# A mixture-of-experts block that scatters its last phase into the output tensor itself

**Trace summary.** One profiled execution on the slowest core, in us unless ns is written; L12 is line 12 of the kernel. 1 busy time (PEld: TensorE's weight loads), 2 busy tenths in 40 slices (PEclk: granted clock), 3 DMA queues, 4 the chain that ended last, 5 costly groups with the idle time before them and its releaser, 6 DMA issues. The chain is left out here.

```text
span 918.1 us, 14493 instructions
## 1 busy us (share of the span) xinstructions
PE 692.0 (75%) x4394; PEld 628.4 (68%) x4395; DVE 484.8 (53%) x1127; ACT 287.8 (31%) x643; POOL 356.0 (39%) x466
## 2 busy tenths in 40 slices
PE   1466677620579999659899999945489889999990
PEld 1356667510478989527788888724489889999990
DVE  3354545458611111156877777748267557766640
ACT  1214424410023233124233333233235424544320
POOL 2122021000034445412344443223385567676672
PEclk9666675565679999969999999976799999999995
DMA  8372092030039998249401000020363352222234
GB/s 260 78 161 46 21 296 106 0 112 4 0 103 312 304 298 247 36 143 353 155 19 35 17 17 0 14 79 0 118 140 95 61 137 37 43 43 46 44 45 112
DMA packets 78386, 94.98 MB, mean 103 GB/s; under 512 B 8480, under 2 KB 69344, under 8 KB 78176
## 3 DMA queue, kind: packets, MB, share of 16 engines
q1 hardware_dynamic: 64160, 76.80, 27.0%
q0 software_dynamic: 11536, 14.94, 9.8%
q10 hardware_dynamic: 2640, 2.62, 0.9%
HBM read 77.68 MB, written 18.56 MB: 105 GB/s over the span
## 5 line engine op out<-in xcount | busy, mean ns | idle before, releaser
L1320 PE MATMUL f_pt<-xparts,cparts 128*128 128x512 f32 x480 | 119.2, 398 | 0.0
L1857 ACT ACTIVATE nh<-npH,c_sb 128x288 f32<-128x288 f32 x128 | 64.1, 501 | 121.0 <-PE npH L1829 121.0
L1320 PEld LDWEIGHTS f_pt<-xparts,cparts 128*128 128x128 f32 x480 | 88.7, 191 | 18.5
L1775 POOL DMA_INDIRECT acc<-nyg,si x51 | 91.3, 1790 | 13.9 <-issue 13.6
L108 POOL TENSOR_TENSOR held<-ones 128x1 f32<-128x1 f32 x134 | 48.5, 362 | 109.4 <-DVE nyg L1876 53.2
L1308 POOL TENSOR_TENSOR hidl<-sums,hidh 128x512 fp32r<-128x512 f32 x40 | 52.1, 1302 | 93.3 <-ACT hidh L1362 93.3
L1827 PE MATMUL npH<-nxh,w1l 128*128 128x288 f32 x256 | 77.9, 304 | 1.6 <-DVE nxl L1869 1.6
L1838 PE MATMUL npY<-nhh,w2l 128*128 128x288 f32 x256 | 78.3, 306 | 0.0
L1840 PE MATMUL npY<-nhh,w2h 128*128 128x288 f32 x256 | 76.7, 300 | 0.0
L1839 PE MATMUL npY<-nhl,w2h 128*128 128x288 f32 x256 | 76.6, 299 | 0.0
L1829 PE MATMUL npH<-nxh,w1h 128*128 128x288 f32 x256 | 76.3, 298 | 0.0
(11 more groups left out here) (345 smaller groups left out, 1510.7 us busy)
## 6 DMA issues: line engine op xcount, KB each, us to landing
w_sb<-in_w SPq DMA_DIRECT2D x32, 1024.0 KB, 8.4
w_sb<-in_v SPq DMA_DIRECT2D x16, 1024.0 KB, 10.5
bias_sb<-in_bias SPq DMA_DIRECT2D x4, 1024.0 KB, 12.8
acc<-zrow SPq DMA_DIRECT2D x1, 2056.0 KB, 16.4
sums<-acc SPq DMA_DIRECT2D x4, 514.0 KB, 5.3
x_sb<-in_x SPq DMA_DIRECT2D x1, 2048.0 KB, 9.9
table<-row ACTq DMA_DIRECT2D x1, 2048.0 KB, 14.6
b_sb<-in_b SPq DMA_DIRECT2D x1, 2048.0 KB, 8.2
```

The source lines that it names most:

```text
L1320: ins = pe.matmul(pp[:, c % 2], cparts[:, u, wn, at], xparts[:, xn, k, chunk], start=(k == 0 and (wn, xn) == (0, 1)), stop=(k == KD - 1 an ...
L1775: pool.indirect_dma_start(acc1, bass.IndirectOffsetOnAxis(ap=si3[:, s:s + 1], axis=0), yg[:, s], None, compute_op=ALU.add).then_inc(scatte ...
```

**Starting point.**

| what | value |
|---|---|
| median of three runs | 922.96 us (919.72 to 931.28) |
| the profiled execution's own time | 919.85 us |
| its span, first to last instruction | 918.1 us |
| TensorE busy | 692.0 us, 75% |
| VectorE busy | 484.8 us, 53% |
| GpSimd busy | 356.0 us, 39% |
| ScalarE busy | 287.8 us, 31% |
| scatters of the second phase (line 1775) | 51, mean 1790 ns |
| gathers of the second phase (line 1764) | 54, mean 943 ns |
| mean granted clock of TensorE | 0.855 |

**Computes.**

```python
def _L1_ffn_ref(x, w_router, w1, b1, w2, b2):
    xf = x.reshape(-1, 256)
    probs = jax.nn.softmax(xf @ w_router, axis=-1)
    topk_w, topk_idx = jax.lax.top_k(probs, 2)
    mask = jax.nn.one_hot(topk_idx, 8, dtype=xf.dtype)
    weights = jnp.sum(topk_w[..., None] * mask, axis=1)
    h = jax.nn.gelu(jnp.einsum('te,ieh->tih', xf, w1) + b1)
    out = jnp.einsum('tih,ihe->tie', h, w2) + b2
    return jnp.sum(out * weights[..., None], axis=1)
...
x = x + _L0_ffn_ref(...)            # x after the first experts: x_sb in the kernel
x = x + _L1_ffn_ref(_L1_cond_ref(x, ...), ...)
return x
```

**Modification.** The accumulator `acc1` goes, and with it its spare rows, their zeros (`zpad`, a memset on GpSimd and a store on SP) and the last block with the copy. x is stored to the output tensor, and the second phase scatters into it. The numbers of the spare lanes stay as they are, 2048 and above; the scatter now has a bound, and lanes beyond it are dropped without an error. As nothing follows the phase any more, GpSimd waits for its last scatters before the block ends.

```diff
-        acc1 = dram("acc1", (B * N + WIDE, D))
+        result = out.rearrange("b n d -> (b n) d")
...
-        zpad = sb("zpad", [P, D], into=late)
...
-                sp.wait_ge(acc1_set, 32)
+                sp.wait_ge(result_set, 16)
...
-                    sp.dma_start(acc1[0:B * N, :].rearrange("(t p) d -> p t d", p=P), x_sb[:]).then_inc(acc1_set, 16)
-                    sp.wait_ge(late_const, 2)
-                    sp.dma_start(acc1[B * N:B * N + WIDE, :].rearrange("(s p) d -> p s d", p=SUB),
-                                 repeat(zpad[0:SUB], NSUB)).then_inc(acc1_set, 16)
+                    sp.dma_start(result.rearrange("(t p) d -> p t d", p=P), x_sb[:]).then_inc(result_set, 16)
...
-                    pool.memset(zpad[:], 0.0).then_inc(late_const, 1)
...
-                            dve.wait_ge(late_const, 3)
+                            dve.wait_ge(late_const, 2)
...
-                            pool.indirect_dma_start(acc1, bass.IndirectOffsetOnAxis(ap=si3[:, s:s + 1], axis=0), yg[:, s], None,
+                            pool.indirect_dma_start(result, bass.IndirectOffsetOnAxis(ap=si3[:, s:s + 1], axis=0), yg[:, s], None,
+                                                    bounds_check=B * N - 1, oob_is_err=False,
                                                     compute_op=ALU.add).then_inc(scattered, 16)
...
-                    scatter(per_block(pool, "pool", body))
+                    blocks_done = per_block(pool, "pool", body)
+                    scatter(blocks_done)
+                    pool.wait_ge(scattered, blocks_done * (16 * NSUB) + 16 * NSUB + 16)
+                    held_here(pool, 1)
...
-        result_out = sem("result_out")
-        with nc.Block() as block:
-            @block.sync
-            def _(sp):
-                sp.dma_start(out.rearrange("b n d -> (b n) d"), acc1[0:B * N, :]).then_inc(result_out, 16)
-                sp.wait_ge(result_out, 16)
```

More of the change, by code:

```diff
@@ L1121, in moe_kernel @@
         c_late = sem("c_late")
-        acc1_set = sem("acc1_set")
+        result_set = sem("result_set")
         x_split, x_kept = sem("x_split"), sem("x_kept")
```

**Predicted.** No engine was always busy; the chain ran through TensorE's second-phase matmuls, with 8.8 us of copying behind. Terms -8.6 - 1.7 - 1.7 + 0.3 = -11.7 us on 919.85 gave 908.2; median named 909.7, own range 907 to 912, wide 904 to 917.

**After the run.** The kernel now needs 0.8% less time.

The changed kernel takes 916.76 us as the median of 20 runs (910.66 to 924.66); the kernel before, on the same chip, 924.6 (916.55 to 934.63). The ratio is 0.992, with a 95% interval of 0.989 to 0.9949: some 7.8 us less, by the interval 4.7 to 10.2. It is inside the wide range (904 to 917) by 0.2 us, outside the forecast's own (907 to 912), and 7.1 us above the number named (909.7). A second comparison, run later beside other kernels, gave 912.98 against 922.49, ratio 0.989 (0.983 to 0.995).

The account below looks back on a forecast made before the run.

Parts of the forecast that it names:

- The last copy: End of the kernel: the copy's block is gone, between 8.4 and 8.8 us gained, taken as -8.6 us.
- The new wait: Kernel end: GpSimd's wait for the last three scatters lies inside the block end, 0 us (from -2.7 to +2.0).
- first rival: Kernel end: block end as short as in the first phase, a further -2.7 us, 905.5 us; chance 0.13.
- the third: Kernel end: the wait is added and not covered, +2.0 us, 910.2 us, with the second rival 912.8; chance 0.10.
- The spare rows' store on SP: SP's queue between the phases: without the zeros TensorE's wait for the gated stage's weights shortens, -1.7 us.
- the bound of 0.8 us: SP's queue: one bound on the store's gain, 0.295 MB of zeros at 350 GB/s.
- The clock behind that wait: Gated stage: with TensorE's wait at 1.4 us instead of 3.07, no stretch at clock 0.50 follows, -1.7 us.
- the second rival: SP's shorter queue brings only 0.8 us and the 2.3 us wait left still costs the clock, 910.8 us; chance 0.15.
- The bound on the rows: Second phase's 51 scatters: register move and lane test cost 0.1 us each, +0.3 us, all at the end.
- d: Second phase: the time by which the bound makes each scatter longer, taken as 0.1 us.
- fourth and fifth rivals: Fourth: test costs 0.52 us per scatter, 914.3 us, 0.07; fifth: GpSimd sets second phase's pace, slower than before, 0.05.
- the sixth: Second phase's scatters: spare lanes' descriptors are made and thrown away, nothing dropped early; no gain counted, inside the forecast.

Follow-up runs that it names:

- e1: The changed kernel without GpSimd's drain at the end of the second expert phase's block, the explicit wait kept; 909.18 us, ratio 0.9881.
- e3: The changed kernel with the store of 288 KB of zeros and its memset put back, into rows nothing reads; 914.71 us, ratio 0.9944.
- e5: The changed kernel with one more drain of GpSimd's software queue ahead of the last block's scatters; 919.44 us, ratio 0.9934.
- e4: The kernel before with only the bound on the rows added to the second phase's scatters; 925.51 us, ratio 1.0104.
- e8: The kernel before with only the bound on the rows added, run a second time; 923.11 us, ratio 1.0003.
- e2: The changed kernel with four experts' second-phase weights queued on SP behind the gated stage's own weight loads; 914.24 us, ratio 0.9937.
- e7: The changed kernel without drains ending both expert phases (last scatters waited for), second-phase weights behind the gated stage's own; 902.64 us, ratio 0.9779.

**Why the prediction was right or wrong.**

Two terms of the sum failed most: the spare rows' store, which was mis-sized, and the clock behind the wait, which hung on that size. The bound and the new wait were a little too low, the copy was right.

**The last copy, -8.6: right**, 8.8 us from the trace. **The new wait, 0: right within 0.3.** The forecast left open what the 6.4 us of block end are and put the case in which the wait does not matter as "clearing up after the scatters, in whichever order". That is what e1 showed for the changed kernel: a drain which starts behind the landing. For the kernel before it is argued from the like length (4.6 against 4.8 us); no run took its drain out. The first rival (the short end of the first phase, -2.7) and the third (+2.0) fall by the measured end, 8.1 us against 7.9. The first phase's end was the wrong row to scale from, since far fewer software DMAs stand behind its drain (35 against 106). Nor is a landing shorter in proportion to the lanes dropped: the last two scatters' 3.3 to 3.4 us became 3.0 to 3.4, and with every lane of a block dropped 2.6 to 3.9 us are left of 3.4 to 4.6. The Trainium skill's page "DMA: Bandwidth & Descriptors", section "Anatomy of one DMA — SWDGE (gpsimd) path", holds about 2.0 us of a landing to be fixed; the trace agrees that most of it is.

**The spare rows' store on SP, -1.7: mis-sized, it is -1.0.** The step that failed is "the slow stretch is the row of this transfer". 177 GB/s at 418 to 420 us was read as the zeros' own rate. The changed kernel stores no zeros and has a stretch of 228 GB/s at the same place in its queue. 0.295 MB in 1.0 us are 295 GB/s, near the rate of the queue around it; the bound of 0.8 us worked out from that rate was the better estimate.

**The clock behind that wait, -1.7: nothing came.** This is the largest miss of the sum. The step that failed is "With a wait of 1.4 us in place of 3.07 I expect no fall": the wait was not 1.4. The store took only 1.0 of the 3.07 us, and the 2.0 to 2.3 that were left still brought the fall, which is the second rival ("the wait of 2.3 us left still costs the clock"). The condition itself was not refuted, as the two executions with 1.5 us had no fall. What the forecast did not see is that this wait's length, and so the fall, differs between executions of one and the same code.

**The bound on the rows, +0.3 at the end: +0.7,** in one place, the last block, for which the forecast had three scatters at 0.1 and, at the upper end, three at 0.52. In the loop d is 0: the later start of a block's first scatter is made up by its shorter issue, and no new wait of TensorE for gathers came (20.2 us in four waits, before 20.1 in four). The first store to `out` landed in 8.6 us, that to the accumulator in 8.4, so that sign of being wrong did not come either. The fourth and fifth rivals, which needed d of 0.5 and 0.7 us at every scatter, are out; the sixth is what happens (11536 packets as before), and the forecast had counted nothing from it.

**From the terms to the number.** The terms give -8.8 where the forecast had -11.7, 2.9 us of the 7.1. Another 1.6 came from naming the middle between the profiled execution's 908.2 and the median's 911.3: the sum belonged on the median, 923.0 - 11.7 = 911.3. The kernel before took 924.6 as the median of the 20 runs of this comparison, not 923.0, which is 1.6. The last 1.0, between -8.8 by stages and -7.8 by medians, is inside the interval, and in the second comparison it has the other sign (-9.5). That the result lies inside the wide range is in part luck: its upper end was set for the third rival and part of the fourth, and neither came. As to the falls of the clock in the second phase, for which the range had kept room: from the first scatter to the last, the loop took 236.7 us before and 239.0 in the changed kernel, but 233.9 in e3 with the same loop:

```profile
L1770 POOL DMA_INDIRECT out<-nyg,si x51: 1414/1457/2859, 668.8 to 907.8; - x51
```

```profile
L1776 POOL DMA_INDIRECT out<-nyg,si x51: 1415/1458/2858, 662.2 to 896.1; - x51
```

Behind the first scatter the granted clock has a mean of 0.97 in the one and 0.99 in the other. The changed kernel's trace has three stretches of 3.4 us at 0.50 there (from 687, 718 and 752 us), e3's has none, and three times 1.7 us are the 5.1 us between 239.0 and 233.9. The waits do not tell them apart: TensorE waits 3.15, 2.80 and 2.98 us for gathers ahead of these falls, and 2.85, 2.62 and 3.01 us in e3 without one. Single executions of the changed kernel lie up to 8 us from their median, those of the kernel before up to 10; that such falls are a good part of it is likely but not shown, as one execution of each is profiled.

**What to carry to other kernels.**

A copy at the very end was worth its own time here, and taking it away uncovered the next thing at the end: look for a block end that lasts microseconds after the last landing, and if GpSimd issued many software DMAs since its last drain, wait for the last of them explicitly and leave the drain out. A transfer removed from a full queue was worth its bytes at about the rate that the queue had on the whole, not at that of the slowest stretch near it. Where a late load holds TensorE, move the transfers that are needed only later behind it: here it took away the wait and the low clock behind it (2.2 to 3.8 us by the traces), while shortening the wait by 1.0 us brought only that 1.0.

**What was unexpected of the hardware.**

- GpSimd's drain of its software DMA queue at a block's end takes 4.8 us behind the last landing with 106 such DMAs since the drain before, 0.5 us with 3, and 8.7 us of GpSimd's time (the landing of the last gathers included) with 103 where a drain was put into the middle of the work (the last two from one execution of e5). What exactly it counts stays open.
- Dropped lanes of a bounded scatter still have their packets (11536 with and without, 800 more of them under 512 B in e4 and e8) and move hardly any data (0.81 MB less). A block with every lane dropped still lands in 2.6 to 3.9 us, against 3.4 to 4.6.
- The bound adds a register move ahead of each scatter; it costs 0.28 us ahead of a loop block's first scatter, which is then 0.28 us shorter, and in all kernels with the bound but e5 0.7 us once, at the last block.
- The low clock behind a wait of 2.0 to 3.1 us came at this place in five executions of five, behind 1.5 us in none of two. The length of the wait does not decide it: 1.95 to 2.00 us at the stage's start brought a fall in four executions of seven, and waits of 2.62 to 3.01 us for gathers brought none in e3, nor one of 2.79 in the kernel before. A low stretch that comes earlier, while the load that TensorE will wait for is on its way, is made up for in these traces, as the wait is shorter by it and brings no second fall (49.3 us from the last rows of x to the last copy with it, 50.9 without); with no such wait ahead it costs its 1.6 us (47.6 in e2, 46.0 in e7).
